# GpSimd's weight pieces at other places of attention, and the last kept rows in another tile

## What was changed

The piece that GpSimd cut second in batch 0 is cut third there, and every later piece moves back by one turn: batch 0 has two cuts instead of three, each middle batch three as before, and the last batch six instead of seven. Two cuts follow the last batch; the first of them waits for the seventh combine (`cb_out`). In the middle batches, the first cut waits for 7 units of scores instead of 8. One piece changes from `cut_first` to `cut_second`, so that they hold nine and seven. The kept rows of the last chunk lie in `ysum`, a tile of the experts' outputs, and no longer in `shared_y`; the wait for their transfer moves from `h_split` of the first tile to the first two `y_sum`.

```diff
--- before.py
+++ after.py
@@ -400,12 +400,12 @@
                                  ws1_d.rearrange("(k p) n -> p k n", p=P)).then_inc(s["ws_in"], 16)
                     sp.dma_start(ws[:, KD * HID:].rearrange("p (k n) -> p k n", k=NH),
                                  ws2_d.rearrange("(k p) n -> p k n", p=P)).then_inc(s["ws_in"], 16)
-                parts_away(1, 3 * b, b, 1)
+                parts_away(1, 0 if first else 3 * b - 1, b, 1)
                 if last:
                     raw_piece(1, 4, 4, 1)
-                    parts_away(0, 10, 6, 0)
-                    raw_piece(0, 7, 7, 0)
-                    parts_away(1, 11, 4, 1)
+                    parts_away(0, 9, 5, 0)
+                    raw_piece(0, 6, 6, 0)
+                    parts_away(1, 10, 4, 1)
                 aug_rows(b, 0)
                 if first:
                     sp.wait_ge(s["masks"], 5)
@@ -414,27 +414,32 @@
                 stack_keys(b, 1)
                 stack_queries(b)
                 if last:
-                    parts_away(0, 12, 7, 0)
-                    raw_piece(0, 8, 6, 1)
                     raw_piece(1, 5, 5, 1)
-                    parts_away(0, 13, 6, 1)
-                    raw_piece(0, 9, 7, 1)
+                    parts_away(0, 11, 6, 0)
+                    raw_piece(0, 7, 7, 0)
+                    parts_away(1, 12, 5, 1)
+                    raw_piece(1, 6, 6, 1)
                 else:
-                    parts_away(0, 3 * b + 1, 2 * b, 0)
+                    if first:
+                        raw_piece(0, 0, 0, 0)
+                    else:
+                        parts_away(0, 3 * b, 2 * b - 1, 0)
                     sp.wait_ge(s["v_set"], b + 1)
                     sp.dma_start(c_raw[:, :, :], cT_d[:, bass.ts(nb, S)].rearrange("(k p) t -> p k t", p=P))\
                         .then_inc(s["c_raw_in"], 16)
+                    if not first:
+                        raw_piece(0, 2 * b, 2 * b, 0)
+                    parts_away(0, 1 if first else 3 * b + 1, 2 * b, 0)
                     raw_piece(0, 2 * b + 1, 2 * b + 1, 0)
-                    parts_away(0, 3 * b + 2, 2 * b + 1, 0)
-                    raw_piece(0, 2 * b + 2, 2 * b + 2, 0)
                     sp.wait_ge(s["w1_ps"], 2 * b + 4)
                     keys_away(b + 1, 0)
                 aug_rows(b, 1)
                 if last:
-                    parts_away(1, 14, 5, 1)
+                    parts_away(0, 13, 7, 0)
+                    raw_piece(0, 8, 7, 1)
+                    parts_away(1, 14, 6, 1)
                     parts_away(0, 15, 7, 1)
 
-            raw_piece(0, 0, 0, 0)
             keys_away(0, 0)
             body(0, True, False)
             with sp.Fori(1, B - 1) as b:
@@ -459,8 +464,8 @@
                 sp.dma_start(we_r[:, e, KD * HID:].bitcast(F), w2_parts[e, 0]).then_inc(s["we_in"], 16)
 
             sp.wait_ge(s["pv_done"], 8 * 2 * B)
-            sp.wait_ge(cut_sent[0], 16 * 10)
-            sp.wait_ge(cut_sent[1], 16 * 6)
+            sp.wait_ge(cut_sent[0], 16 * 9)
+            sp.wait_ge(cut_sent[1], 16 * 7)
             for e in range(EARLY):
                 load_expert(e)
             sp.wait_ge(s["eb_in"], 32)
@@ -636,27 +641,27 @@
                     split(a_s, x_raw, (("x_raw_in", 16 * b + 32), ("qk2_ps", 4 * b + 4)), "xa_split", b + 1)
                 if first:
                     value_rows(b, first)
-                pool.wait_ge(s["a_red"], UNITS * 2 * b + (1 if first or last else UNITS // 2))
-                cut(1, b, 3 * b)
-                cut(0, 2 * b, 3 * b + 1)
+                pool.wait_ge(s["a_red"], UNITS * 2 * b + (1 if first or last else 7))
+                cut(1, b, 0 if first else 3 * b - 1)
+                if not first:
+                    cut(0, 2 * b - 1, 3 * b)
                 if last:
-                    cut(1, 4, 11)
-                    cut(0, 7, 12)
+                    cut(1, 4, 10)
+                    cut(0, 6, 11)
                 if not first:
                     value_rows(b, first)
                 if not last:
                     split(c_s, c_raw, (("v2_ps", 2 * b + 2), ("c_raw_in", 16 * b + 32)), "ctx_split", b + 1)
-                    cut(0, 2 * b + 1, 3 * b + 2)
+                    cut(0, 2 * b, 1 if first else 3 * b + 1)
                 else:
-                    cut(0, 8, 13)
+                    cut(1, 5, 12)
                 if not first:
                     norm_pow(2 * b, 1)
                     norm_x2(b - 1, 2 * b)
                 if not last:
                     norm_pow(1 if first else 2 * b + 1, 0)
                 else:
-                    cut(1, 5, 14)
-                    cut(0, 9, 15)
+                    cut(0, 7, 13)
                 pool.wait_ge(s["aug_ready"], 2 * b + 2)
                 if not last:
                     keep_x1(b + 1)
@@ -675,6 +680,9 @@
             with pool.Fori(1, B - 1) as b:
                 body(b, False, False)
             body(B - 1, False, True)
+            pool.wait_ge(s["cb_out"], 2 * B - 1)
+            cut(1, 6, 14)
+            cut(0, 8, 15)
             norm_pow(2 * B - 1, 1)
             pool.wait_ge(s["at_ps"], B)
             pool.wait_ge(s["cb_out"], 2 * B)
@@ -1040,7 +1048,7 @@
                 h_out(0)
                 act.wait_ge(s["sy_out"], CHUNKS)
                 act.dma_start(row_sum[(CHUNKS - 1) * CT:CHUNKS * CT, :].rearrange("(n p) d -> p n d", p=P),
-                              shared_y[:, 2 * ((CHUNKS - 1) % KEPT):2 * ((CHUNKS - 1) % KEPT) + 2, :]).then_inc(s["last_kept"], 16)
+                              ysum[:, :, :]).then_inc(s["last_kept"], 16)
                 gelu(0)
                 high(2, 0)
                 for t in range(FETCHED - 2):
@@ -1430,7 +1438,7 @@
                     h = slice(i * NH // 2, (i + 1) * NH // 2)
                     dve.wait_ge(s["sh_out"], 4 * c + 2 * i + 2)
                     if not c:
-                        dve.wait_ge(cut_sent[1], 16 * 6)
+                        dve.wait_ge(cut_sent[1], 16 * 7)
                     if c:
                         dve.wait_ge(s["sy_ps"] if i else s["sh_used"], c)
                     nc.vector.tensor_copy(h_s[:, 0, h, :], h_full[:, h, :]).then_inc(s["sh_split"], 1)
@@ -1438,6 +1446,8 @@
                     lo_of(h_s[:, 1, h, :], h_full[:, h, :], h_s[:, 0, h, :], "sh_split")
 
             def kept_rows(c):
+                if c == CHUNKS - 1:
+                    return ysum[:, :, :]
                 return shared_y[:, 2 * (c % KEPT):2 * (c % KEPT) + 2, :]
 
             def y_in(c):
@@ -1606,9 +1616,9 @@
                 def h_split(t):
                     if not (isinstance(t, int) and t == 0):
                         dve.wait_ge(s["y_ps"], t)
+                    else:
+                        dve.wait_ge(s["kept_out"], 16 * (CHUNKS - 1))
                     for c in range(2):
-                        if isinstance(t, int) and t == 0:
-                            dve.wait_ge(*((s["kept_out"], 16 * (CHUNKS - 1)), (s["last_kept"], 16))[c])
                         h = slice(c * NH // 2, (c + 1) * NH // 2)
                         dve.wait_ge(s["hT_out"], 2 * t + 1 + c)
                         nc.vector.tensor_copy(h_hi[:, h, :], hT[:, h, :]).then_inc(s["h_cut"], 1)
@@ -1634,6 +1644,8 @@
                     dve.wait_ge(s["y_ps"], t + 1)
                     if free:
                         dve.wait_ge(s["y_out"], t - 1)
+                    else:
+                        dve.wait_ge(s["last_kept"], 16)
                     nc.vector.tensor_tensor(ysum[:, q, :], ps[:, 6, 0:D],
                                             b2b[:, bass.ds(e, 1), :].rearrange("p o d -> p (o d)"), ALU.add)\
                         .then_inc(s["y_sum"], 1)
```

## What the kernel has to compute

```python
x = layernorm(x + attn(x))            # causal, one head of 256; D = 256, B = 4, S = 512
# cross attention, 16 heads of 16, blocks of 128 keys:
loc_p   = softmax(Qb @ Kb.T * scale)                  # own block
cross_p = softmax(mask(Qb @ Kw.T * scale))            # own block and its neighbours
x = layernorm(x + (loc_p @ Vb + cross_p @ Vw) @ Wo.T + bo)
# mixture of 8 experts, HID = 1024, two per token, and a shared expert:
top_w, top_i = top_k(x @ gate_w + gate_b, 2); gw = softmax(top_w)
for e in range(8):
    out += combine[:, e] * (gelu(x @ w1[e] + b1[e]) @ w2[e] + b2[e])
shared = gelu(x @ ws1 + bs1) @ ws2 + bs2
x = layernorm(x + out + shared)
```

## The kernel as it stood

| | |
|---|---|
| time, median of 3 runs | 773.63 us (770.93 to 774.95) |
| profiled execution: its own time | 773.3 us |
| profiled execution: span | 771.5 us |
| mean granted TensorE clock | 0.971 |
| busy: TensorE matmul | 707.3 us (92%) |
| busy: VectorE | 588.6 us (76%) |
| busy: ScalarE | 434.5 us (56%) |
| busy: GpSimd | 315.6 us (41%) |
| share of the chain that ended last: TensorE, VectorE, DMA, GpSimd | 73%, 13%, 6%, 2% |

### One profiled run, no edit

How to read it: one execution, slowest core, us unless ns; L and a number is a source line. 1 busy time by engine, 2 the same in 40 slices (tenths; PEclk the granted TensorE clock), 3 DMA queues, 4 the chain that set the end, 5 groups by cost and what they waited for, 6 DMA issues and landing times.

```text
span 771.5 us, 17402 instructions
## 1 busy us (share of the span) xinstructions
PE 707.3 (92%) x5326; PEld 597.6 (77%) x5327; DVE 588.6 (76%) x1078; ACT 434.5 (56%) x1005; POOL 315.6 (41%) x228
## 2 busy tenths in 40 slices
PE   7776899999999999889999999899999999999981
PEld 5754767696759676655999998789999999999970
DVE  2759687979797976777579965678888888888875
ACT  1231365536653666356523224688888888888844
POOL 4777042517251727380030011234555444555435
PEclk9989899999999999999999999999999999999995
DMA  9133736182617267722541047996666666666673
GB/s 292 43 101 126 172 110 182 56 192 87 181 54 178 98 202 278 196 93 105 218 161 39 28 191 287 354 291 204 198 188 187 184 197 202 204 198 192 184 228 104
DMA packets 53790, 130.88 MB, mean 170 GB/s; under 512 B 6192, under 2 KB 32816, under 8 KB 46832
## 3 DMA queue, kind: packets, MB, share of 16 engines
q1 hardware_dynamic: 45264, 113.51, 45.7%
q0 software_dynamic: 7344, 10.23, 5.8%
q10 hardware_dynamic: 1136, 6.55, 2.4%
HBM read 95.41 MB, written 34.74 MB: 169 GB/s over the span
## 4 chain that ended last, share of the span: by engine, by line
PE 73%; DVE 13%; DMA 6%; issue 4%; POOL 2%; ACT 1%; ACTq 0%; DVEq 0%; POOLq 0%; SPq 0%
PE ps L300 34%; PE ps L1992 5%; PE ps L2222 4%; PE ps L2226 4%; PE ps L2223 4%; PE ps L2200 4%; PE ps L1966 3%; PE ps L2020 3%; PE ps L1952 2%; PE ps L2014 2%; PE ps L2041 2%; DVE mx L1319 2%; DMA row_sum<-yw,tab_f 2%; PE ps L1748 1%; DMA lo_odd<-w_parts 1%
## 5 line engine op out<-in xcount | busy, mean ns | idle before, releaser
L735 POOL DMA_INDIRECT row_sum<-yw,tab_f x36 | 82.9, 2302 | 118.2 <-DMA row_sum<-yw,tab_f 113.1
L1319 DVE TENSOR_REDUCE mx<-ps 128x4 f32<-128x512 f32 (+1 forms) x128 | 102.7, 818 | 16.9 <-PE ps L1992 15.8
L1006 ACT ACTIVATE hT<-ps,b1T 128x128 f32<-128x128 f32 x312 | 85.0, 384 | 34.0 <-PE ps L2200 34.0
L899 ACT ACTIVATE pT<-ps 128x256 f32<-128x256 f32 x128 | 49.2, 385 | 71.3 <-PE ps L2014 63.5
L2222 PE MATMUL ps<-we_r,h_hi 128*128 x312 | 80.8, 292 | 4.4 <-DVE h_hi L1614 3.9
L712 POOL DMA_INDIRECT xs<-x_rows,tab_f x39 | 41.2, 1055 | 82.3 <-DVE tab_f L1578 57.0
L1992 PE MATMUL ps<-k_stack,q_stack 96*128 96x256 f32 (+1 forms) x256 | 69.3, 352 | 5.0 <-DVE mx L1319 2.7
L1992 PEld LDWEIGHTS ps<-k_stack,q_stack 96*128 96x128 f32 x256 | 38.7, 188 | 32.1 <-issue 18.1
L2222 PEld LDWEIGHTS ps<-we_r,h_hi 128*128 128x128 f32 x312 | 58.9, 189 | 5.5 <-issue 5.5
L902 ACT ACTIVATE pT<-ps 128x256 f32<-128x256 f32 (+1 forms) x128 | 62.3, 487 | 0.1
L300 PE MATMUL ps<-home_even,xT 128*128 128x512 f32 x240 | 61.6, 406 | 0.0
(11 more groups left out here) (288 smaller groups left out, 1731.7 us busy)
## 6 DMA issues: line engine op xcount, KB each, us to landing
lo_even<-w_parts SPq DMA_DIRECT2D x17, 1024.0 KB, 5.2
lo_odd<-w_parts SPq DMA_DIRECT2D x16, 1024.0 KB, 5.1
w_parts<-cut_first SPq DMA_DIRECT2D x10, 1024.0 KB, 6.4
we<-in_w SPq DMA_DIRECT2D x8, 1024.0 KB, 7.1
we_r<-w_parts SPq DMA_DIRECT2D x8, 1024.0 KB, 10.4
k_stack<-k_rows SPq DMA_DIRECT2D x24, 256.0 KB, 4.8
w_parts<-cut_second SPq DMA_DIRECT2D x6, 1024.0 KB, 4.1
cut_first<-in_w SPq DMA_DIRECT2D x10, 512.0 KB, 3.6
```

The lines of the kernel that those rows point to most:

```text
L735: pool.indirect_dma_start(out=row_sum, out_offset=bass.IndirectOffsetOnAxis(ap=rows_of_tile[:, t:t + 1], axis=0), in_=yw[:, q, :], in_offs ...
L899: nc.scalar.activation(pT[:, m % 2, u % 2, 0:2 * P], ps[:, bank, 256:512], ACT.Exp, scale=SCALE2)\
L1006: last = nc.scalar.activation(hT[:, c, :], ps[:, 4 + c // 4, (c % 4) * P:(c % 4 + 1) * P], ACT.Gelu, bias=b1T[:, bass.ds(e * NH + c, 1)])
L1319: nc.vector.tensor_reduce(mx[:, i, 2 * p:2 * p + 2, r0:r0 + nb], ps[:, 2 * ((u + flip) % 2):2 * ((u + flip) % 2) + 2, 0:nb * P].rearrange( ...
```

## Timing with the edit

The kernel now needs 1.3% less time.

The changed kernel takes 762.74 us (median of 4 runs, 761.28 to 764.19) beside 772.79 us of the kernel before (median of 4): the ratio is 0.9872, with a 95% interval of 0.9832 to 0.9912, or about 10 us less. Its profiled execution took 761.28 us.

A forecast was written before the change was run, and what follows sets the result against it. The prediction took the chain of waits through VectorE, with TensorE waiting for `aug` rows, as the bound; -3.0 - 3.0 - 1.0 - 1.5 + 1.0 = -7.5 us, 766.1 from 773.6, range 761.5 to 770.5 us.

The forecast's parts named there:

- A VectorE operation on SBUF stands until the running cut is over: At the end of a cross-attention score half: the 128x32 subtraction takes 0.21 us free of GpSimd, 2.40 beside a cut.
- Batch 0: Losing the cut behind the first removes two `aug` waits: 1.86 + 2.40 us become about 0.4; 3.9 gained, 3.0 counted.
- Last batch: The cut overlapping `dloc` and `aug` moves behind the combine: 1.38 + 2.30 us become about 0.4; 3.3 gained, 3.0 counted.
- Middle batches: In the two middle batches, the small shift operation's 1.98 us wait shrinks by roughly 0.9 us each; 1.0 counted in all.
- The late cuts cost 1.0 us: Four GpSimd operations of about 2 us meet the split of the shared expert's weights; VectorE has some slack; 1.0 us charged.
- Kept rows: First expert tile: second half of `h_hi` no longer waits for the last kept rows (8.57 us in chain); 1.5 us counted.
- The way to a slower time: Late cuts hold weight operations and shared expert's bias load, about 8 us; TensorE takes half the gains: about 777.5 us.

## Looking back

### Why the prediction was right, and where its terms were off

The forecast was a gain of 7.5 us, to 766.1 us with a range of 761.5 to 770.5; the kernel took 762.74 us, inside the range, and the gain was 10.05 us. The main cause is what it named first: **small VectorE operations no longer stand behind GpSimd's cuts at the ends of two score halves, where TensorE waits for them.** In the traces these two waits account for about 6.4 us (3.0 in batch 0, 3.4 in the last batch), and the last kept rows in another tile for 3.3: 9.7 us together. With the cuts at their new places alone, and the last kept rows where they were, the kernel took 763.41 us, 0.9872 of the kernel before (0.9830 to 0.9914), which by time would leave little to the kept rows; the traces and the times do not agree on that share. Two terms of the sum, 1.0 us of gain and 1.0 us of cost, did not show at all, and that they cancel is luck.

Point by point:

- *A VectorE operation on SBUF stands until the running cut is over.* Right for the subtractions and casts of the `aug` rows, too wide as it stands: a reduction was not held. In batch 0 the cast and the subtraction of `aug` took 1.86 and 2.40 us of the chain of waits beside a cut and take 0.12 and 0.21 without one. Putting GpSimd operations of the same size back, with no transfer, held two operations of this chain for 1.77 and 2.30 us again, and the rest of the batch from `ncross` on took 19.88 us, as with the old cuts (mean 19.83) and not as with the new (mean 16.83). The Trainium skill, in "SBUF — State Buffer", section "Who interferes with whom", says that VectorE and GpSimd share one pair of SBUF ports as an exclusive lock that is held for a whole instruction, that a VectorE operation with two SBUF inputs contends with a GpSimd operation that reads SBUF, and that `tensor_reduce` on this chip never contends. By that rule the subtraction waits and the reduction does not: the trace agrees, with 2.40 us for the subtraction, and 0.25 us for the reduction that makes `ncross`, ahead of the rows of batch 0, in every trace, while a GpSimd operation of a cut ran.
- *Batch 0: 3.0 us of 3.9 counted, as TensorE may become the limit.* Right. From the start of `ncross` to the next rows of causal attention, the batch took 18.95 to 20.39 us in three traces with the cuts of batch 0 as before and 16.63 to 17.21 in four with the change: 3.0 us less between the means. On VectorE, from `ncross` to the key rows behind `aug`, 6.15 us became 2.23, so 3.9 us less; the rest of the batch then took 14.4 to 15.0 us instead of 14.2 (14.3 and 13.1 in the other two traces as before). With that goes TensorE's clock. In windows of 4 us (busy us of PE, PEld, DVE, ACT and POOL, then PE's granted clock, the DMA share and GB/s), first the kernel before, then the changed one:

```profile
72.00:76.00 4.00, 0.00 (x0) 0.00 (x0) 3.90 (x5) 0.57 (x1) 3.92 (x3) 0.79 0.29 122
76.00:80.00 4.00, 1.09 (x5) 0.51 (x5) 3.96 (x6) 0.25 (x1) 2.16 (x1) 0.50 0.36 140
80.00:84.00 4.00, 4.00 (x17) 4.00 (x18) 3.50 (x7) 0.88 (x4) 0.00 (x0) 0.50 0.49 94
84.00:88.00 4.00, 4.00 (x26) 3.73 (x26) 1.69 (x4) 1.60 (x5) 0.00 (x0) 0.93 1.00 189
```

```profile
72.00:76.00 4.00, 1.15 (x6) 0.87 (x7) 3.90 (x9) 0.59 (x2) 1.36 (x1) 0.87 0.43 176
76.00:80.00 4.00, 4.00 (x19) 4.00 (x18) 3.03 (x7) 1.00 (x4) 0.00 (x0) 0.50 0.93 234
80.00:84.00 4.00, 4.00 (x22) 3.63 (x21) 1.69 (x4) 0.85 (x4) 0.00 (x0) 0.78 1.02 166
```

  TensorE stands idle while VectorE makes the rows, and its clock falls to 0.50 (1.2 GHz). In the kernel before, part of the slow time lies in the wait itself (76 to 80 us, 1.09 us busy); in this trace of the changed one TensorE is busy for nearly all of it. So less than the 3.9 us came out. The shortest of the three stretches as before, 18.95 us, is one in which the clock came back sooner: from 8 to 12 us behind the start of `ncross` it was 0.82 there and 0.50 in the other two.
- *Last batch: 3.0 us of 3.3 counted.* Close. From the first half of the last batch to the seventh combine, two traces with the cuts as before took 45.14 and 44.10 us and six without a cut in that place 41.04 to 41.96: 3.4 us less between the means. With the last two cuts alone moved, it was 41.11.
- *Middle batches: 1.0 us.* Not shown. The shift operation went from 1.98 to 1.06 us, by as much as forecast, but the stretch from batch 0 to the last batch took 212.29 to 213.08 us in four traces with this part of the change and 212.58 to 212.83 in three without. In the middle batches of the changed kernel, TensorE's scores hold the place in the chain of waits in which the shift stood before.
- *The late cuts cost 1.0 us.* Nothing: from the seventh combine to the last split of the shared expert's `h_s`, every trace has 120.1 to 120.2 us. The weight split did take 6.17 us instead of 3.51; but VectorE had been waiting for TensorE in the kernel before, 2.28 us ahead of the first copy of `oT` behind the split and 2.33 ahead of the second, and the longer split used up the first wait and part of the second (1.79 us are left). From the start of the split to the second copy it is 13.63 us before and 13.64 now.
- *Kept rows: 1.5 us, since the expert weights load at that time.* The mechanism was right and the size short, by the traces: tile 1 starts 3.1 to 3.6 us sooner after tile 0 (3.3 between the means), and the tiles behind do not give this back, to the end of the kernel. Timed, the part brought 3.2 us on the kernel before (ratio 0.9959, 0.9928 to 0.9989) but only 0.7 us on the changed kernel, from runs that spread over 5 to 6 us. Six of the eleven runs of the changed kernel without this part had a mean granted clock of 0.980 to 0.982, and none of its ten runs with it was above 0.977; why, no trace shows. How much of the 10 us is its own stays open.
- *The way to a slower time*, late weights and a late bias load for the shared expert, did not come: the weight split was held, but so was the second late cut (its two operations took 2.88 and 4.31 us for 1.89 and 2.37), and the shared expert's stretch was as long as before.

### What to carry to other kernels

Look in the timeline for tiny operations of VectorE that last as long as the GpSimd operation beside them: where TensorE waits for such a row, move the GpSimd work, even to a place where it slows a longer VectorE operation that has slack behind it. A wait that stands in front of a shared tile goes away when its last user is put in another tile, which needs no faster transfer. When the differences are 3 us in 770, set the traces side by side by the marks of one engine: some stretches that a change does not touch repeat within 0.1 us, where the totals spread by 5 us. Others differ by 1 to 2 us with nothing changed in them, as batch 0 does, where TensorE's clock falls and rises; for those, take several traces.

### What the runs showed of the hardware that was not expected

The hold goes both ways: beside VectorE's split of the shared expert's weights, two GpSimd operations took 2.88 and 4.31 us instead of 1.89 and 2.37. And it lets operations through one at a time. The `aug` rows are a chain of six small VectorE operations, the reduction `ncross` and five behind it. From its start to the next operation it took 1.08 us with no GpSimd operation beside it (last batch of the changed kernel), 2.23 beside the end of one (batch 0 of the changed kernel), 4.30 to 4.34 beside two (last batch with the cuts as before) and 5.86 to 6.15 beside three (batch 0 as before, or with GpSimd operations of the same size put there). So in these traces the cost went by how many GpSimd operations lay across the chain.

Executions differ from their start: the first rows of batch 0 came 34.0 to 38.1 us after it in eight traces, a spread as large as one part of this change. Ahead of them the kernels differ by one load of 512 KB alone, which the changed one makes later; with it in its old place the rows came at 35.6 to 37.4 us, without it at 34.0 to 38.1.

TensorE's clock fell in one execution where it did not in others. In the kernel with the two added GpSimd operations, windows of 8 us at 138 and 146 us:

```profile
138.00:146.00 8.00, 8.00 (x53) 5.14 (x50) 4.68 (x8) 3.88 (x9) 7.22 (x4) 0.50 0.33 131
146.00:154.00 8.00, 8.00 (x48) 4.87 (x52) 3.46 (x5) 3.25 (x8) 0.00 (x0) 0.50 0.00 1
```

TensorE was busy throughout at the lower level (1.2 GHz). From 130 to 134 us it had been busy for 2.88 us at 1.00, and from 134 to 138 the granted clock was already 0.59 on average. The changed kernel's first trace shows 1.00 in the same two windows of 8 us. The stretch between batch 0 and the last batch took 221.44 us in this execution instead of about 213: some 8 us, more than the two waits in attention that the change took away.
